# State-space stage: every decay in a three-bank PSUM ring, and ScalarE's fills moved by one unit

**Profile.** The page is one execution under the profiler, slowest core; times in us unless marked ns, Lnnn a source line. Parts: engine busy times, 40 slices in busy tenths (PEclk is TensorE's granted clock), DMA queues, the critical chain, the costliest instruction groups (busy, mean ns, idle before and its releaser), DMA issues. The chain is left out here.

```text
span 776.8 us, 11304 instructions; the slowest of 8 cores (773.4 to 776.8 us)
## 1 busy us (share of the span) xinstructions
PE 563.9 (73%) x3464; PEld 364.9 (47%) x3464; DVE 576.5 (74%) x1034; ACT 413.4 (53%) x1217; POOL 399.3 (51%) x340
## 2 busy tenths in 40 slices
PE   4687755359893658867787677785766689969895
PEld 1344434235562335544555454554543455545563
DVE  3778845647785069999998989999967556737986
ACT  1588812137463367667575757654313667617552
POOL 4364421214343158888877777868616460403452
PEclk9899955669997668999988979988797675559999
DMA  7750010000000075370625163424000000000000
GB/s 183 193 163 1 2 34 0 0 1 1 2 1 29 2 216 155 64 219 10 208 48 171 17 203 62 157 57 162 0 1 17 1 1 1 1 1 1 1 16 15
DMA packets 20183, 46.98 MB, mean 60 GB/s; under 512 B 6318, under 2 KB 9471, under 8 KB 19354
## 3 DMA queue, kind: packets, MB, share of 16 engines
q1 hardware_dynamic: 20122, 46.25, 20.9%
HBM read 45.46 MB, written 0.79 MB: 60 GB/s over the span
## 5 line engine op out<-in xcount | busy, mean ns | idle before, releaser
L2026 POOL TENSOR_TENSOR ss_push<-ss_b_all,ss_drive 128x1024 f32<-128x1024 f32 x64 | 156.0, 2440 | 25.8 <-DVE ss_drive L1501 25.2
L1777 ACT ACTIVATE ss_decay_ps<-ss_delta,ss_neg_a 128x254 f32<-128x254 f32 x224 | 95.2, 463 | 82.4 <-DVE ss_state_ps L1900 79.4
L1900 DVE TENSOR_TENSOR_SCAN ss_state_ps<-ss_decay_ps,ss_push 128x512 f32<-128x512 f32 x112 | 131.2, 1217 | 8.5 <-POOL ss_push L2026 2.6
L1911 DVE TENSOR_TENSOR ss_part<-ss_state_ps,ss_c_all 128x1024 f32<-128x1024 f32 x64 | 78.3, 1224 | 8.3 <-PE ss_y_ps L1596 6.3
L1596 PE MATMUL ss_y_ps<-ss_part,w_first_ident 128*128 128x256 f32 x256 | 74.3, 418 | 0.0
L2038 POOL TENSOR_TENSOR ss_folded_part<-ss_part 128x256 f32<-128x256 f32 x64 | 47.7, 746 | 49.8 <-DVE ss_part L1911 49.8
L1592 PE MATMUL ss_y_ps<-ss_folded_part,w_first_ident 128*128 128x256 f32 x128 | 46.5, 449 | 27.6 <-POOL ss_folded_part L2038 27.4
L1596 PEld LDWEIGHTS ss_y_ps<-ss_part,w_first_ident 128*128 128x128 f32 x256 | 54.9, 215 | 9.6
L1342 POOL TENSOR_TENSOR em_hid_low<-em_hid,em_hid_high 128x512 f16<-128x512 f32 x24 | 27.7, 1159 | 52.5 <-ACT em_hid_high L1105 51.9
L452 ACT ACTIVATE ca_probs<-ca_scores,ca_neg_max 128x128 f32<-128x128 f32 x128 | 45.7, 402 | 8.4 <-DVE ca_neg_max L518 8.4
L1342 POOL TENSOR_TENSOR gm_hid_low<-gm_hid,gm_hid_high 128x512 f16<-128x512 f32 x24 | 27.8, 1160 | 42.9 <-ACT gm_hid_high L1105 42.4
(11 more groups left out here) (416 smaller groups left out, 1597.0 us busy)
## 6 DMA issues: line engine op xcount, KB each, us to landing
ss_b_all<-bc_dram SPq DMA_DIRECT2D x32, 512.0 KB, 9.5
ss_c_all<-bc_dram SPq DMA_DIRECT2D x32, 512.0 KB, 10.7
w_moe_d_gate<-d_gate SPq DMA_DIRECT2D x1, 1024.0 KB
w_moe_d_up<-d_up SPq DMA_DIRECT2D x1, 1024.0 KB
w_moe_d_down<-d_down SPq DMA_DIRECT2D x1, 1024.0 KB
w_moe_e_gate<-e_gate SPq DMA_DIRECT2D x1, 1024.0 KB, 5.2
w_moe_e_up<-e_up SPq DMA_DIRECT2D x1, 1024.0 KB, 8.0
w_moe_e_down<-e_down SPq DMA_DIRECT2D x1, 1024.0 KB, 10.8
```

Source lines behind the costliest of these rows:

```text
L1777: last = nc.scalar.activation(seq(decay_at(g, u)[:, i, :]), seq(delta[:, slot, h, :]), ACT.Exp, scale=neg_a[:, h, CH * c + i:CH * c + i + 1])
L1900: nc.vector.tensor_tensor_scan(flat(state_ps[:, n % SLOTS]), flat(decay_at(g, u)), flat(push_all[:, n % PUSHES]), 0.0, ALU.mult, ALU.add). ...
L1911: nc.vector.tensor_tensor(part[:, first:first + 2], state_ps[:], rows, ALU.mult).then_inc(weighted, 1)
L2026: nc.gpsimd.tensor_tensor(push_all[:, first:first + 2], rows, drive[:, slot].unsqueeze(2).to_broadcast([128, 2, CH, N]), ALU.mult).then_in ...
```

**Starting point.**

- median of 3 runs: 782.47 us (778.77 to 806.89)
- profiled execution: 778.58 us, span of its slowest core 776.8 us
- spans of the eight cores: 773.4 to 776.8 us, granted TensorE clock 0.823 to 0.833
- busy of the span: PE 563.9 us (73%), DVE 576.5 us (74%), ACT 413.4 us (53%), POOL 399.3 us (51%)
- VectorE busy, 350 to 385 us (state-space stage): 33.86 of 35 us
- GpSimd busy, same stretch: 28.40 of 35 us
- ScalarE busy, same stretch: 23.22 of 35 us

**Task.**

```python
D_MODEL, D_INNER, D_CONV, D_STATE, DT_RANK = (128, 256, 4, 16, 64)
def mamba_block(x, in_w, in_b, conv_w, conv_b, xp_w, dt_w, dt_b, A_log, D_ssm, out_w, out_b):
    B, T, _ = x.shape
    xz = x @ in_w.T + in_b
    xm, res = jnp.split(xz, 2, axis=-1)
    ...
    xm = jax.nn.silu(xc.transpose(0, 2, 1) + conv_b)
    x_dbl = xm @ xp_w.T
    delta = jax.nn.softplus(x_dbl[..., :DT_RANK] @ dt_w.T + dt_b)
    Bm = x_dbl[..., DT_RANK:DT_RANK + D_STATE]
    Cm = x_dbl[..., DT_RANK + D_STATE:]
    A = -jnp.exp(A_log)
    def step(h, ins):
        d_t, B_t, C_t, u_t = ins
        dA = jnp.exp(d_t[:, :, None] * A)
        h = h * dA + (d_t * u_t)[:, :, None] * B_t[:, None, :]
        y = jnp.einsum('bds,bs->bd', h, C_t)
        return (h, y)
    ...
    y = ys.transpose(1, 0, 2) + xm * D_ssm
    y = y * jax.nn.silu(res)
    return y @ out_w.T + out_b
...
out1 = mb(rmsnorm(x, norm1_w))
x1 = x + out1
out2 = mb(rmsnorm(x1, norm2_w))
out2 = memory_attend(out2, proj_write_w, proj_read_w, decay)
return x1 + out2
```

**Patch.**

`spare` and the bookkeeping around it go: every unit's decays are written to, and scanned from, the ring in PSUM, the unit's running number modulo 3. The fill of a unit waits for the scan three units back. ScalarE issues the fills of units 2c + 3 and 2c + 4 in the pair's place c, where before it issued those of 2c + 4 and 2c + 5; its other work at c comes ahead of them as before. It thus stands between the fill of an even unit and that of the next odd one, and no longer between an odd unit's and the next even one's. GpSimd's clearing of `spare` goes too.

```diff
-    SPARE = (2, 3)
-    AHEAD = 2
...
-        spare = s.sb("spare", [128, len(SPARE), CH, N])
...
-        def decay_at(g, u):
-
-            if u in SPARE:
-                return spare[:, SPARE.index(u)]
-            return decay_ps[:, ring_units(g, u) % RING]
-
-        def decay_user(g, u):
-
-            if u in SPARE:
-                return UNITS * (g - 1) + u
-            m = ring_units(g, u) - RING
-            return ring_order[m] if m >= 0 else -1
+        def decay_at(n):
+
+            return decay_ps[:, n % RING]
...
-                    after(act, scanned, decay_user(g, u) + 1)
+                    after(act, scanned, n - RING + 1)
...
-                def terms(g, slot, c):
-
-                    decays(g, slot, 2 * c)
-                    decays(g, slot, 2 * c + 1)
+                def decays_of(g, slot, u):
+
+                    if u < UNITS:
+                        decays(g, slot, u)
+                    elif g + 1 < V:
+                        decays(g + 1, 1 - slot, u - UNITS)
...
-                        if c < PAIRS - AHEAD:
-                            terms(g, slot, c + AHEAD)
-                        elif more:
-                            terms(g + 1, 1 - slot, c + AHEAD - PAIRS)
+                        decays_of(g, slot, 2 * c + RING)
+                        decays_of(g, slot, 2 * c + 1 + RING)
...
-                for c in range(1, AHEAD):
-                    terms(0, 0, c)
+                decays(0, 0, 2)
...
-                for i in range(len(SPARE)):
-                    ins = nc.gpsimd.memset(spare[:, i].rearrange("p c (b t) -> p (c b) t", b=G)[:, :, 0:1], 0.0)
-                ins.then_inc(zeroed, 1)
```

More of the change, by code:

```diff
@@ L1674, in _ @@
                 pe.wait_ge(d_ok, 2)
-                pe.wait_ge(zeroed, 5)
+                pe.wait_ge(zeroed, 4)
                 turn_x(0)
@@ L1773, in decays @@
                     act.wait_ge(delta_ok, g + 1)
-                    after(act, scanned, decay_user(g, u) + 1)
+                    after(act, scanned, n - RING + 1)
                     for i in range(CH):
                         seq = lambda a: a.rearrange("p (b t) -> p b t", b=G)[:, :, 1:]
-                        last = nc.scalar.activation(seq(decay_at(g, u)[:, i, :]), seq(delta[:, slot, h, :]), ACT.Exp,
+                        last = nc.scalar.activation(seq(decay_at(n)[:, i, :]), seq(delta[:, slot, h, :]), ACT.Exp,
                                                     scale=neg_a[:, h, CH * c + i:CH * c + i + 1])
                     last.then_inc(decayed, 1)
-                def terms(g, slot, c):
-                    decays(g, slot, 2 * c)
-                    decays(g, slot, 2 * c + 1)
+                def decays_of(g, slot, u):
[3 more added lines that the diff above has]
+                        decays(g + 1, 1 - slot, u - UNITS)
                 def copy_outT(g):
@@ L1843, in _ @@
                 act.wait_ge(half_ok, 1)
-                act.wait_ge(zeroed, 5)
+                act.wait_ge(zeroed, 4)
                 scale_x(0)
@@ L1899, in scan @@
                     flat = lambda a: a.rearrange("p i t -> p (i t)")
-                    nc.vector.tensor_tensor_scan(flat(state_ps[:, n % SLOTS]), flat(decay_at(g, u)), flat(push_all[:, n % PUSHES]), 0.0, ALU.mult, ALU.add).then_inc(scanned, 1)
+                    nc.vector.tensor_tensor_scan(flat(state_ps[:, n % SLOTS]), flat(decay_at(n)), flat(push_all[:, n % PUSHES]), 0.0, ALU.mult, ALU.add).then_inc(scanned, 1)
                 def weigh(g, c):
```

**Estimate beforehand.** The prediction took VectorE to bound the state-space stage. From 780.5 us it took 14 for the scans and 4 for waits on TensorE's sums, and added 10 for late fills of unit 9: 772.5 us, range 763 to 780.

**After the run.** Faster: a run takes 0.94% less time than it did.

| | before | changed |
|---|---|---|
| median, 15 runs each | 781.3 us | 773.03 us |
| lowest | 778.69 us | 770.82 us |
| ratio to before, 95% interval | | 0.9906 (0.9876 to 0.9935) |
| spans of the eight cores, profiled execution | 773.4 to 776.8 us | 763.2 to 769.8 us |
| granted TensorE clock of the cores | 0.823 to 0.833 | 0.828 to 0.838 |

The kernel is 8.3 us faster by the medians, and 0.9% by the ratio. The medians are over all executions and the ratio over the fast ones alone, since a few executions of either kernel fell into a slower state. The last line is the state-space stage, worked out from the starts of the scans and gatings in each core's trace: it alone is 9.5 us shorter. Before, the eight cores fall into two groups, 289.4 to 289.6 us and 293.0 to 293.2 us; after, they lie between 281.4 and 284.2 us.

The account below looks back on a forecast made before the run.

Parts of the forecast that it names:

- The 16 scans will cost what the others do: State-space stage, VectorE: with decays in PSUM, 16 scans drop from 2.095 us to the others' 1.217, 14 us less.
- The earlier copy of x: ScalarE's copy comes earlier among the fills, TensorE's sums are released earlier; about 4 of VectorE's 6.3 us wait go.
- Unit 9 is filled late behind the softplus: In six steps with both gating and softplus, VectorE waits about 1.6 us for ScalarE's fill; 9 to 10 us return.
- 406.9 less 405.4: Step times in us: unit 9 filled at 406.9 or so, scan 9 due at 405.4.
- The softplus: ScalarE, ahead of unit 9's fill: from 404.92 us to the next fill at 408.64, taken as 3.7 us.
- TensorE's chain from the gating's end to delta's projection: Gating ends at 393.1 us, delta is projected by 402.97, shortened about 0.6 us to 402.4; the softplus waits for it.
- The due time: VectorE's scan 9 due 12.3 us after the gating, at 405.4 us: seven scans and three weighings of 1.2 to 1.3.
- The sum: Whole kernel: 780.5 - 14 - 4 + 10 = 772.5 us.
- starting value of 780.5 us: Time of the kernel before the change, from which the forecast's terms were taken.
- The strongest way to a slower kernel: Softplus and copies wait longer for TensorE at its lower clock: 4 us in six or seven steps, some 787 us.

**Why the prediction of 772.5 us was right, and which step of it was not.**

The main cause of the 8.3 us (781.3 to 773.0) is that VectorE's scans no longer collide with GpSimd's pushes. Of the 16 scans that read their decays from SBUF, those of steps 0 to 5 were held up by a push beside them: 32.8 us for the 16, where 16 scans from PSUM take 19.5. With all decays in PSUM the 128 scans together take 150.7 us instead of 164.0. Two runs show that it is the collision and not the place of the data as such. With all decays in PSUM and nothing else changed the kernel took 770.2 us. With the decays left in SBUF, and only the one push that met them held until they were done, it took 769.7 us, and the long pair of scans took 2.50 us instead of 4.61.

Step by step:

- *The 16 scans will cost what the others do, 14 us less, all on the path.* Right: 13.3 us by busy time, and with this step alone the stage got 11.7 us shorter (291.3 to 279.6 us), with one new late fill of 1.6 us in it. The prediction took the price from the mean of 2.095 us and did not say where it came from; the mean hides that four of the 16 were never slow and that in each of steps 1 to 5 the second scan of the pair took 3.3 us.
- *The earlier copy of x takes away about 4 of the 6.3 us that the weighing waits for TensorE's sums.* Right in kind: with the new order the wait is gone altogether, 6.3 us in the profiled core. Other cores had waited only 2.7 us before, so that 4 is a fair mean. A wait of 1.0 us for the copy of the output went too, which was not forecast.
- *Unit 9 is filled late behind the softplus, 1.6 us in each of six steps, 9 to 10 us.* This is the step that failed, in place and in size, though its sum came out near. Measured are 8.8 us in the profiled core, but 3.9 of them are the fill of unit 3 in step 0, behind the silus, which the prediction did not price; unit 9 costs 0.84 us in step 0, which has no gating and was not among the six, 1.10 in steps 3 to 5, 0.76 in step 6, and nothing in steps 1 and 2. The prediction's own figures give 1.5 us a step (406.9 less 405.4), and two of its terms were off. The softplus took 3.47 us (403.73 to 407.20) and not 3.7, the figure of a single step. And TensorE's chain from the gating's end to delta's projection was put at 9.3 us, from one step at a mixed clock: it needs 8.97 us where the granted clock over the head of the step is 0.87, and 7.33 us where it is 1.00, and there the fill is in time. The due time was right: scan 9 could have begun 12.35 us after the gating's end, and the prediction had 12.3. With the fill of unit 9 put ahead of the softplus, and nothing else changed, the kernel took 766.2 us instead of 773.0, and these waits were gone: the late fill was a true cost of the new order.
- *The sum.* On the profiled cores: 13.3 + 6.3 + 1.0 saved, 8.8 given back, 11.8 us; the stage got 11.2 us shorter between them (293.0 to 281.8 us). Over all cores it is 9.5 us in the median, and 8.3 us in the time. The prediction had 8 us. That is closer than its steps deserve: the missed 3.9 us of step 0 and the overrated stalls of unit 9 offset each other. Its starting value of 780.5 us stands in no row either; the measured median is 781.3, and the same terms taken from that give 773.3, still beside the measured 773.0.

What the prediction did not see is that the order, as the change has it, was no help. With the new order but the decays of units 2 and 3 left in SBUF, the kernel took 781.45 us beside 781.39: 4.7 us of late fills stood against the saved waits for the sums. With the ring, the old order took 770.2 us and the new one 773.0, 2.8 us more; the intervals of the two ratios (to 0.9881 and from 0.9876) just meet, but the stage spans, 279.5 to 280.4 us and 281.4 to 284.2 us over the eight cores, do not overlap. The long scans had given ScalarE 2.3 us in each of steps 1 to 5 in which to be late unseen; once they are short, the softplus behind an even unit shows. With the new order and long scans the profiled core had no late fill in those steps. What the order saves at TensorE's sums is real all the same: with the one fill put ahead of the softplus the stage took 276.7 us, 2.9 us less than with the old order.

The strongest way to a slower kernel, stalls of 4 us a step, did not come: the longest one at unit 9 was 1.1 us in the profiled core and 1.15 us in any core. Why the clock was at its lower level in a part of step 3 and not in step 1 isn't settled by these runs.

**What to carry to other kernels.**

When the same instruction has two durations in one profile, ask what ran beside the long ones before blaming the memory they read. Here moving one operand to PSUM and holding back one push by 2.4 us were worth about the same, and the second needs no buffer at all. A group's mean hides this, the minimum and maximum show it. When such a collision goes, look for the engine that was late in its shadow: under the new order the fill behind the softplus hid in it, and moving that one fill ahead was worth 6.8 us more. And price the first step by itself, since its work comes in another order than that of the steps that follow.

**What the runs showed of the hardware.**

- In these traces an operation of VectorE with both inputs in SBUF that starts beside a running push lasts at least until the push has ended, however small it is. In the changed kernel the 128x2 subtraction of the norm takes 2.23 us, and ends when the push does; undisturbed it takes 0.16 us. The scans with one input in PSUM stayed at 1.22 us beside the same pushes. Timeline of the changed kernel:

```profile
497.45 2.34 POOL L2005 TENSOR_TENSOR ss_push<-ss_b_all,ss_drive 128x1024 f32<-128x1024 f32 x1
497.58 2.23 DVE L146 TENSOR_TENSOR ss_halves<-ss_stats 128x2 f32<-128x2 f32 x1
```

- In the kernel before, ScalarE's exponential of 128x254 has a median of 457 ns into PSUM and of 504 ns into SBUF. The Trainium skill ("ScalarE: Activation LUTs", section "ACT is a hardware spline evaluator") names PSUM as the destination of lower latency for an activation; the trace agrees, with 47 ns. No run shows what this is worth to the kernel's time.
